# One head of each set of four weighed on GpSimd instead of two, with the order of all engines laid out anew

### What does this kernel compute?

```python
x = layernorm(x + attention(x, adj))      # 8 heads of 16; log(adj + 1e-6) is added to the scores
x = layernorm(x + gated_graph(x, adj))    # 5 GRU steps, message = A.T @ (h @ weight[l]), A = (adj != 0)
x = layernorm(x + gcn(x, adj))            # D^-1/2 adj D^-1/2 @ (x @ W.T + b)
x = layernorm(x + gin(x, adj))            # relu(((1+eps) x + adj @ x) @ W1 + b1) @ W2 + b2

# attention
scores = q @ k.T / sqrt(16) + log(adj + 1e-6)
out = softmax(scores) @ v @ Wo.T + bo
```

### What does the change do?

`BY_POOL` goes from 2 to 1: GpSimd weighs head 0 of each set (8 operations in all instead of 16), VectorE weighs heads 1 to 3 from their PSUM banks (24 instead of 16), and the exponentials of these eight heads now stay in PSUM. The bodies of the functions are as before. The orders of all engines and the use of the banks are laid out anew; the kinds of steps and their numbers are the same but for `weigh`, `weigh_in_place` and `warm_up` (24 warm-up matmuls in 6 steps before, 31 in 10 after, of which 19 in 9 steps stand among the last layers). The queue of loads begins with the first part of the query and key weights instead of the turned features.

```diff
-WARM_UPS = (12, 2, 5, 1, 3, 1,)
+WARM_UPS = (12, 2, 1, 2, 2, 2, 2, 4, 2, 2,)
...
-BY_POOL = 2
+BY_POOL = 1
...
     "sync": """
-        load_turned:0 load_qk_weights:0.1 load_qk_weights:0 load_attention_weights:0 load_turned:1 load_tail_weights:0
-        load_group:0 load_turned:2 load_adj:0 load_gru_weights:0 load_adj:1 load_group:1 load_group:3 load_adj:2
+        load_qk_weights:0 load_turned:0 load_qk_weights:0.1 load_attention_weights:0 load_turned:1 load_tail_weights:0
+        load_group:0 load_turned:2 load_gru_weights:0 load_adj:0 load_group:1 load_adj:1 load_group:3 load_adj:2
...
     "gpsimd": """
-        make_blank:0 make_one_rows:0 make_consts:0 make_blank:0.1 weigh_in_place:0.0 weigh_in_place:0.1
-        first_residual:0 without_diagonal:0 without_diagonal:1 weigh_in_place:0.2 weigh_in_place:0.3
-        weigh_in_place:1.0 without_diagonal:2 first_residual:1 weigh_in_place:1.1 weigh_in_place:1.2
+        make_blank:0 make_one_rows:0 make_blank:0.1 make_consts:0 first_residual:0 weigh_in_place:0.0
+        without_diagonal:0 weigh_in_place:0.1 without_diagonal:1 first_residual:1 weigh_in_place:1.0
+        without_diagonal:2 first_residual:2 weigh_in_place:1.1 inverse_root_degree:0 inverse_deviation:0
...
     "vector": """
-        low_input_weights:0 lower_queries:2.1 sums_inverse:1.0 weigh:2.0 normalise:1.0 weigh:2.1 first_rows_low:0
-        sums_inverse:1.1 normalise:1.1 weigh:2.2 weigh:2.3 maxes:3.0 maxes:3.1 first_rows_low:0.1 maxes:3.2 maxes:3.3
+        maxes:2.7 low_hidden_weights:0 low_input_weights:0 sums_inverse:1.0 lower_queries:2.1 normalise:1.0 weigh:2.0
+        sums_inverse:1.1 weigh:2.1 normalise:1.1 degrees:2 first_rows_low:0 weigh:2.2 weigh:2.3 weigh:2.4
+        first_rows_low:0.1 weigh:2.5 maxes:3.0 maxes:3.1 add_attention:1 maxes:3.2 statistics:1 sums_inverse:2.0
...
     "tensor": """
-        first_dense:1 turn_last:3.1 first_dense:1.1 last_sums:2 last_dense:1 turn_second:3 first_dense:2
-        second_dense:3 first_dense:2.1 second_sums:3 last_dense:2 turn_second:3.1 warm_up:0.4 second_dense:3.1
-        last_sums:3 first_dense:3 second_sums:3.1 first_dense:3.1 last_dense:3 last_sums:3.1 first_dense:3.2
-        first_dense:3.3 last_dense:3.1 warm_up:0.5
+        second_sums:2 last_dense:0 last_sums:1 turn_last:3 first_dense:1 first_dense:1.1 turn_last:3.1 last_sums:2
+        last_dense:1 turn_second:3 first_dense:2 second_dense:3 first_dense:2.1 turn_second:3.1 second_sums:3
+        last_dense:2 second_dense:3.1 last_sums:3 second_sums:3.1 warm_up:0.5 first_dense:3 first_dense:3.1
+        warm_up:0.6 last_dense:3 warm_up:0.7 warm_up:0.8 last_sums:3.1 warm_up:0.9 first_dense:3.2 first_dense:3.3
+        last_dense:3.1
```

More of the change, by code:

```diff
@@ L62 @@
[L62 to L66, removed]
@@ new lines @@
+        state_low:2.1 inverse_deviation:3 inverse_deviation:3.4 state_low:0.2 state_low:3.0 with_own_state:0
+        state_low:1.2 state_low:3.1 state_low:2.2 without_diagonal:3 scale_rows:0 state_low:0.3 inverse_root_degree:2
+        state_low:1.3 with_own_state:1 state_low:3.2 state_low:2.3 scale_rows:1 with_own_state:2 state_low:0.4
+        state_low:1.4 state_low:3.3 state_low:2.4 inverse_deviation:0.1 state_low:3.4 inverse_deviation:1.1
+        inverse_deviation:0.2 inverse_deviation:2.1 last_residual:0 scale_rows:2 with_own_state:3
@@ L80 @@
[L80 to L84, removed]
@@ L100 @@
[L100 to L104, removed]
+        queries:0.0 queries:0.1 values:0 exps:0.0 queries:1.0 keys:1.0 exps:0.1 exps:0.2 queries:1.1 exps:0.3
@@ new lines @@
+        raise_adj:0 keys:1.1 queries:2.0 keys:2.0 exps:0.4 input_weights:0 exps:0.5 exps:0.6 heads_out:0.0
+        input_weights:0.1 input_weights:0.2 exps:0.7 input_weights:0.3 raise_adj:1 exps:1.0 exps:1.1 exps:1.2
+        input_weights:0.4 exps:1.3 values:1 heads_out:0.1 values:2 queries:2.1 raise_adj:2 keys:2.1 attended:0
+        attended:0.1 exps:1.4 exps:1.5 exps:1.6 exps:1.7 high_weights:0 queries:3.0 keys:3.0 norm0:0 queries:3.1
+        norm0:0.1 heads_out:1.0 heads_out:1.1 first_state:0 exps:2.0 first_rows_high:0 exps:2.1 first_state:0.1
@@ new lines @@
+        first_rows_high:0.1 exps:2.2 exps:2.3 exps:2.4 exps:2.5 keys:3.1 exps:2.6 exps:2.7 raise_adj:3 attended:1
+        state_high:0 heads_out:2.0 attended:1.1 values:3 heads_out:2.1 norm0:1 attended:2 sums_high:0 hidden_half:0
+        attended:2.1 norm0:1.1 first_rows_high:1 first_state:1 first_rows_high:1.1 reset_gate:0 first_state:1.1
+        state_high:1 norm0:2 update_gate:0 exps:3.0 exps:3.1 sums_high:1 first_rows_high:2 candidate:0 hidden_half:1
+        exps:3.2 norm0:2.1 exps:3.3 state_high:0.1 reset_gate:1 first_rows_high:2.1 first_state:2 first_state:2.1
@@ new lines @@
+        update_gate:1 state_high:2 candidate:1 heads_out:3.0 exps:3.4 exps:3.5 sums_high:2 state_high:1.1 exps:3.6
+        exps:3.7 hidden_half:2 sums_high:0.1 reset_gate:2 update_gate:2 heads_out:3.1 candidate:2 hidden_half:0.1
+        sums_high:1.1 state_high:2.1 reset_gate:0.1 attended:3 update_gate:0.1 attended:3.1 candidate:0.1
+        hidden_half:1.1 reset_gate:1.1 norm0:3 update_gate:1.1 first_rows_high:3 sums_high:2.1 norm0:3.1 first_state:3
+        first_rows_high:3.1 state_high:0.2 first_state:3.1 state_high:3 candidate:1.1 hidden_half:2.1 sums_high:3
@@ new lines @@
+        reset_gate:2.1 state_high:1.2 update_gate:2.1 hidden_half:3 reset_gate:3 candidate:2.1 update_gate:3
+        sums_high:0.2 candidate:3 sums_high:1.2 state_high:3.1 hidden_half:0.2 reset_gate:0.2 state_high:2.2
+        update_gate:0.2 candidate:0.2 hidden_half:1.2 reset_gate:1.2 state_high:0.3 sums_high:3.1 update_gate:1.2
+        hidden_half:3.1 candidate:1.2 sums_high:2.2 reset_gate:3.1 hidden_half:2.2 update_gate:3.1 state_high:1.3
+        reset_gate:2.2 sums_high:0.3 candidate:3.1 hidden_half:0.3 state_high:3.2 update_gate:2.2 candidate:2.2
@@ new lines @@
+        reset_gate:0.3 sums_high:1.3 state_high:2.3 update_gate:0.3 hidden_half:1.3 candidate:0.3 reset_gate:1.3
+        sums_high:3.2 state_high:0.4 update_gate:1.3 hidden_half:3.2 candidate:1.3 reset_gate:3.2 sums_high:2.3
+        state_high:1.4 update_gate:3.2 hidden_half:2.3 candidate:3.2 sums_high:0.4 reset_gate:2.3 hidden_half:0.4
+        update_gate:2.3 state_high:3.3 reset_gate:0.4 candidate:2.3 update_gate:0.4 sums_high:1.4 candidate:0.4
+        hidden_half:1.4 reset_gate:1.4 state_high:2.4 sums_high:3.3 update_gate:1.4 hidden_half:3.3 reset_gate:3.3
@@ new lines @@
+        maxes:0.4 lower_queries:0.0 maxes:0.5 make_ident16:0 maxes:0.6 maxes:0.7 make_ones:0.1 centre_tail:0
+        lower_queries:0.1 weigh:0.0 weigh:0.1 tail_consts:0 weigh:0.2 maxes:1.0 maxes:1.1 maxes:1.2 maxes:1.3
+        halve_biases:0 maxes:1.4 maxes:1.5 maxes:1.6 connected:0 maxes:1.7 weight_range:0 weigh:0.3 degrees:0
+        lower_queries:1.0 weight_range:0.1 weight_range:0.2 weigh:0.4 connected:1 weight_range:0.3 weigh:0.5
+        lower_queries:1.1 weigh:1.0 sums_inverse:0.0 weight_range:0.4 weigh:1.1 weight_range:0.5 normalise:0.0
@@ new lines @@
+        first_rows_low:0.1 weigh:2.5 maxes:3.0 maxes:3.1 add_attention:1 maxes:3.2 statistics:1 sums_inverse:2.0
+        maxes:3.3 add_attention:1.1 sums_inverse:2.1 normalise:2.0 shifted:1.0 normalise:2.1 statistics:1.4 maxes:3.4
+        maxes:3.5 add_attention:2 shifted:1.4 sums_low:0 maxes:3.6 statistics:2 lower_queries:3.0 add_attention:2.1
+        first_rows_low:1 shifted:2.0 first_rows_low:1.1 gated:0 maxes:3.7 statistics:2.4 before_tanh:0 old_state:0
+        sums_low:1 renew:0 shifted:2.4 weigh:3.0 new_state:0 weigh:3.1 weigh:3.2 lower_queries:3.1 gated:1
@@ new lines @@
+        first_rows_low:2 before_tanh:1 first_rows_low:2.1 old_state:1 renew:1 new_state:1 weigh:3.3 sums_low:2
+        sums_inverse:3.0 weigh:3.4 weigh:3.5 normalise:3.0 gated:2 before_tanh:2 old_state:2 sums_low:0.1 renew:2
+        sums_inverse:3.1 new_state:2 normalise:3.1 sums_low:1.1 gated:0.1 before_tanh:0.1 add_attention:3 statistics:3
+        add_attention:3.1 old_state:0.1 shifted:3.0 statistics:3.4 connected:3 renew:0.1 shifted:3.4 new_state:0.1
+        first_rows_low:3 sums_low:2.1 gated:1.1 first_rows_low:3.1 before_tanh:1.1 old_state:1.1 renew:1.1
@@ new lines @@
+        new_state:1.1 sums_low:3 gated:2.1 before_tanh:2.1 old_state:2.1 gated:3 before_tanh:3 old_state:3
+        sums_low:0.2 renew:3 new_state:3 renew:2.1 sums_low:1.2 new_state:2.1 gated:0.2 before_tanh:0.2 old_state:0.2
+        renew:0.2 new_state:0.2 gated:1.2 degrees:3 sums_low:3.1 before_tanh:1.2 old_state:1.2 sums_low:2.2 renew:1.2
+        new_state:1.2 gated:3.1 before_tanh:3.1 old_state:3.1 sums_low:0.3 renew:3.1 new_state:3.1 gated:2.2
+        before_tanh:2.2 old_state:2.2 renew:2.2 new_state:2.2 gated:0.3 sums_low:1.3 before_tanh:0.3 old_state:0.3
@@ new lines @@
+        renew:0.3 new_state:0.3 gated:1.3 sums_low:3.2 before_tanh:1.3 old_state:1.3 renew:1.3 new_state:1.3 gated:3.2
```

(116 more changed lines are left out.)

100 lines of the change are left out of this document (17 added, 83 removed).

### What did one profiled run look like?

The page is one execution under the profiler, slowest core; times in us unless marked ns, Lnnn a source line. Parts: engine busy times, 40 slices in busy tenths (PEclk is TensorE's granted clock), DMA queues, the critical chain, the costliest instruction groups (busy, mean ns, idle before and its releaser), DMA issues.

```text
span 213.3 us, 4982 instructions; the slowest of 8 cores (210.5 to 213.3 us)
## 1 busy us (share of the span) xinstructions
PE 194.5 (91%) x1726; PEld 119.4 (56%) x1729; DVE 171.1 (80%) x401; ACT 157.2 (74%) x338; POOL 99.1 (46%) x115
## 2 busy tenths in 40 slices
PE   7789999999999999899979998999998999899571
PEld 2266567766877565465345544544555566677450
DVE  0189999999999997879889998999999987746311
ACT  2126488599968999599968887989795799866521
POOL 6000682937941859623558422325212153485721
PEclk9999999999999999999999999999999999999965
DMA  5717814000000006220222342225200200011100
GB/s 91 206 73 175 306 36 150 20 5 3 5 0 5 0 10 91 52 51 0 52 51 52 65 82 49 49 49 101 43 6 2 52 0 2 0 52 49 49 25 26
DMA packets 20807, 11.40 MB, mean 53 GB/s; under 512 B 17328, under 2 KB 17968, under 8 KB 20784
## 3 DMA queue, kind: packets, MB, share of 16 engines
q1 hardware_dynamic: 20784, 11.09, 22.0%
HBM read 5.85 MB, written 1.05 MB: 32 GB/s over the span
## 4 chain that ended last, share of the span: by engine, by line
DVE 23%; PE 13%; ACT 8%; DMA 7%; issue 5%; POOL 2%; POOLq 0%; DVEq 0%; ACTq 0%; SPq 0%
DMA hn<-h 7%; PE bank L1420 4%; PE bank L1206 4%; DVE bank L1093 3%; DVE bank L1107 3%; DVE hn L1085 2%; DVE hT L1113 2%; DVE kept L1099 2%; DVE x L1122 2%; PE bank L1412 2%; DVE stats L1026 2%; DVE agg L1078 2%; POOL h L672 2%; ACT squares L773 1%; ACT hn L836 1%
## 5 line engine op out<-in xcount | busy, mean ns | idle before, releaser
L1325 PE MATMUL bank<-h,w_hh 128*128 128x512 f16 x180 | 45.4, 379 | 1.1 <-DVE x L1122 0.8
L1325 PE MATMUL bank<-agg,w_in 128*128 128x512 f16 x180 | 45.2, 379 | 0.0
L672 POOL TENSOR_TENSOR h<-hT,h 128x512 f16<-128x512 f32 x20 | 23.2, 1159 | 43.4 <-ACT h L805 43.3
L667 POOL TENSOR_TENSOR e<-e,adj_eps 128x512 f32<-128x512 f32 x16 | 20.4, 1300 | 23.7 <-ACT adj_eps L710 22.2
L615 POOL TENSOR_TENSOR rstd<-var_eps,power 128x2 f32<-128x2 f32 (+1 forms) x23 | 19.4, 842 | 22.3 <-DVE var_eps L1031 21.5
L1325 PEld LDWEIGHTS bank<-h,w_hh 128*128 128x128 f16 x180 | 16.7, 98 | 19.5 <-DVE x L1122 1.0
L1325 PEld LDWEIGHTS bank<-agg,w_in 128*128 128x128 f16 x180 | 16.7, 98 | 17.9 <-issue 1.4
L975 DVE TENSOR_REDUCE maxima<-bank 128x4 f32<-128x512 f32 x32 | 20.4, 685 | 1.0 <-PE bank L1261 0.9
L823 ACT ACTIVATE t_r<-bank,b_half,half_unscale 128x512 f32<-128x512 f32 x20 | 15.5, 783 | 2.7 <-PE bank L1325 2.6
L836 ACT ACTIVATE hn<-bank,w_gru 128x512 f32<-128x512 f32 x20 | 13.5, 682 | 5.2 <-DVE bank L1093 5.2
L817 ACT ACTIVATE bank<-bank,b_half,half_unscale 128x512 f32<-128x512 f32 x20 | 14.8, 750 | 3.1 <-PE bank L1325 3.0
(11 more groups left out here) (130 smaller groups left out, 408.8 us busy)
## 6 DMA issues: line engine op xcount, KB each, us to landing
xT<-in_x_T SPq DMA_DIRECT2D x4, 256.0 KB, 4.2
x<-in_x SPq DMA_DIRECT2D x4, 256.0 KB, 6.3
adjT<-in_adj_T SPq DMA_DIRECT2D x4, 256.0 KB, 7.4
adj<-in_adj SPq DMA_DIRECT2D x4, 256.0 KB, 5.6
out<-x SPq DMA_DIRECT2D x3, 256.0 KB, 2.5
w_tail<-in_tail SPq DMA_DIRECT2D x1, 457.5 KB, 6.2
w_gru<-in_gru SPq DMA_DIRECT2D x1, 387.0 KB, 9.4
w_l<-in_L_weight_T SPq DMA_DIRECT2D x1, 320.0 KB, 7.3
```

Source lines behind the costliest of these rows:

```text
L667: pool.tensor_tensor(ev, ev, adj_eps[t % PAIR][:], ALU.mult).then_inc(prob_sb[1].sem, 1)
L672: pool.tensor_tensor(h16[t % LANES][:, 1, cols], hT[t][:, cols], h16[t % LANES][:, 0, cols], ALU.subtract).then_inc(hlo_sb[t], 1)
L1325: ins = pe.matmul(dst[:, 0:CW], w(a)[:, cols], state(b), start=(start and n == 0), stop=(stop and n == 2))
```

### How fast was the old version?

| what | value |
|---|---|
| time, median of 3 runs | 214.29 us (213.97 to 215.98) |
| the profiled execution, its own time | 215.81 us |
| its span on the slowest core | 213.3 us (the cores: 210.5 to 213.3) |
| TensorE busy | 194.5 us, 91% |
| VectorE busy | 171.1 us, 80% |
| ScalarE busy | 157.2 us, 74% |
| GpSimd busy | 99.1 us, 46% |
| chain that ended last, largest engine shares | DVE 23%, PE 13%, ACT 8%, DMA 7%, issue 5% |

### What was predicted before the run?

While the heads are weighed TensorE and VectorE were taken as full, GpSimd's throughput not the limit; at the end the clock counts. 214.3 + 1.5 - 1.0 - 1.4 = 213.4 us, range 209.5 to 217.5 us.

### Did it help?

New time over old: 0.9915, so faster.

The new kernel takes 213.0 us (median of 12 runs) against 214.25 us for the kernel before (12 runs beside it): ratio 0.9915, 95% interval 0.9888 to 0.9941, so 0.9% faster. Eleven of the new kernel's twelve runs lie between 212.81 and 213.31 us, while those of the kernel before range from 213.56 to 217.22 us.

The account below looks back on a forecast made before the run.

Parts of the forecast that it names:

- The clock at the end: Last products, 205 to 210 us: more warm-up matmuls between them hold the clock up, saving 0.9 us there, 1.4 us in all.
- VectorE's added work: Head weighing, about 20 to 83 us: VectorE gains 5.4 us; later idle time absorbs much, so 1.5 us reaches the end.
- The new order and the shorter waits on GpSimd: Around the attention: `attend` starts about 0.5 us sooner and GpSimd's small steps queue less; 1 us given back.
- The other side: VectorE limits up to 90 us, all 5.4 us delays GRU steps, clock still falls: about 219 us; over 1% slower, 0.27.

### Why was the prediction right in its sum and wrong in two of its terms?

**The main cause of the outcome.** The new kernel is 0.9% faster (213.0 us against 214.25) because its eight cores end together, not because a typical core got shorter. Run side by side again, with the kernel before at 215.74 us and the new one at 213.12 us, the median core takes 210.9 us in both, and the slowest takes 213.3 us before and 211.4 us after. Two things made single cores slow before: TensorE's clock fell near the end, and TensorE waited for the DMA that turns the GRU's state. Either one is enough. With the old last warm-ups put back into the new kernel, 41 of 64 cores lost clock, the slowest core took 213.4 us and the kernel 215.35 us. With the new last warm-ups in the old order no core had a low mean clock, but the waits stayed, cores lay between 208.8 and 214.5 us, the slowest took 212.9 us and the kernel 214.9 us. With the wait on the turned state taken away as well (the product then reads the state unturned, so it is a test of the time only) the slowest core took 209.4 us and the kernel 211.36 us. Another 0.8 us of the gain lies outside the spans of the cores and stays open. The waits alone do not put the cores in order in the kernel before: two of its cores waited 2.6 and 2.7 us in total, kept their clock, and were its earliest at 210.5 and 210.7 us.

**The clock at the end: right.** The prediction said that more warm-up matmuls between the last products would hold the clock and save 0.9 us in the last eight products and 1.4 us in all. The eight products went from 2.05 to 1.13 us, the four before them from 1.73 to 1.10 us. Taken out of the new kernel the warm-ups cost 2.2 us (215.35 against 213.12), put into the old one they gave 0.5% (ratio 0.9946, interval 0.9901 to 0.9990), about 1 us, though there the slowest core gained only 0.2 us; the forecast lies between. The Trainium skill, in "TensorE: Matmul & The Clock Gate", section "What's actually happening", says that "the default state is throttled, and activity releases the throttle". The traces agree: with twelve matmuls that nobody reads among the last products the stretch from 200 to 205 us is granted 1.00 and the next five microseconds 0.86, with the old last warm-ups in the same order 0.69 and 0.50.

**VectorE's added work: wrong, by a factor of three.** The prediction let 1.5 us of the added 5.4 us reach the end, because VectorE had 2.5 us free from 75 to 90 us and 4.2 us later. With the split made alone in the old order, every added step right ahead of VectorE's next one of its kind, the kernel was 4.4 us slower (219.25 against 214.9) and the median core 5.1 us. The failed step is counting later idle time as room for earlier work. Between 10 and 90 us VectorE did no more work than before the split (74.6 of 80 us in both), so the whole 5.4 us were pushed behind 90 us. From there to 150 us it had 6.1 us idle, but TensorE was busy 60.00 of 60 us and could not catch up. TensorE's work done by 90 us fell from 77.7 to 72.2 us. The new order let VectorE do 76.8 us of work in the same 80 us.

**The new order and the shorter waits on GpSimd: wrong size and wrong reason.** The prediction gave them 1 us back, with `attend` (the step that takes the four weighed heads) starting 0.5 us sooner and small steps on GpSimd waiting less. There was no such wait to shorten: in the profiled execution of the kernel before, TensorE stood idle for the weighed heads once on each core, 0.3 us, and then for one of VectorE's, never for one of GpSimd's. All that VectorE, ScalarE and TensorE waited for GpSimd there are two waits of VectorE behind 190 us, far from the attention. The first `attend` began at 28.0 us instead of 24.8, and the last at 89.9 instead of 86.0. The new order is worth much more than 1 us, but only for the split: the median core of the new kernel is at 210.9 us, the same as with two heads in the same order (210.8), while in the old order the split costs 5.1 us. Where both have the new last warm-ups, split and order together gave 1.8 us (213.1 against 214.9): 4.4 us lost by the split in the old order, 6.1 us won back by the order. With the old last warm-ups in both they gave nothing that can be measured (ratio 0.9986, interval 0.9945 to 1.0027). The prediction had 0.5 us lost, as 1.5 less 1.0. So two terms were too small, by 2.9 and 5.1 us, with opposite signs, and that the sum came within 0.4 us of the measured time is luck in these two. Which moves of the order carry the split was not tried.

**What the prediction did not have: the wait on the turned state.** With two heads on GpSimd, TensorE waits for it up to 2.7 us in total on a core (kernel before), 4.7 us (with new last warm-ups) and 3.4 us (new order); with one head never over 1.2 us, in four profiled executions and in both orders. In the new order two heads instead of one leave the median core alone and make the slowest 1.3 us later (212.7 against 211.4); a part of that is the clock, which fell on seven of 72 cores. So in the new order the split does pay, and not by shorter waits for GpSimd. The likely way, which was not tried by itself: it moves the last group's attention later (its last `attend` from 86.4 to 88.6 us on the eight cores with two heads, from 88.3 to 89.9 with one), and that work then stands where TensorE waited for the turn, so that TensorE is busy 60.00 of 60 us from 90 to 150 us instead of 57.29 in the kernel before. The Trainium skill, in "DMA: Bandwidth & Descriptors", section "Rules for kernel authors", advises to issue a DMA early, compute, and wait late, so that its fixed cost is overlapped. The traces agree: the turn lands 3.1 us after its issue in the median in every kernel here, and on two of the new kernel's eight cores TensorE does not wait for it at all, on the other six 0.7 us.

**The other side.** The prediction's way to 219 us had the whole 5.4 us delay the GRU steps and the clock fall as well. The first half is what the split alone does (219.25 us), though there the clock held; the new order is what kept it from happening.

### What carries over to other kernels?

Where the metric is the slowest of several cores, read the spans and clocks of all of them before the profile of one: a change can be worth a per cent by taking away waits that only some cores and some runs have. Where two things each make a core late, taking one away can show next to nothing: here the slowest core took 213.4 us with one left, 212.9 us with the other, and 211.4 us with neither. Idle time is room for moved work only if it stands ahead of what waits for that work. A change of an engine's share and the order built around it have to be priced apart, since each alone here (4.4 us lost, 6.1 us won) was worth several times their sum.
